# Fused attention and product-key experts: group stages interleaved in one turn, with two gate buffers

**Profile.** How to read it: one execution, slowest core, us unless ns; L and a number is a source line. 1 busy time by engine, 2 the same in 40 slices (tenths; PEclk the granted TensorE clock), 3 DMA queues, 4 the chain that set the end, 5 groups by cost and what they waited for, 6 DMA issues and landing times.

```text
span 2958.7 us, 54135 instructions
## 1 busy us (share of the span) xinstructions
PE 2439.5 (82%) x16608; PEld 1700.5 (57%) x16608; DVE 2492.0 (84%) x10934; ACT 1385.2 (47%) x2359; POOL 246.0 (8%) x254
## 2 busy tenths in 40 slices
PE   5989889899989338888888888888888888888879
PEld 3444444344444237666676776666667767666667
DVE  4777778778777799999899999998999999989982
ACT  3878778788788322332423423324234133232331
POOL 0000000000000011010110110101101101011010
PEclk9999999999999759889898998898989988989979
DMA  5000000000010000000000000000000000000000
GB/s 153 5 1 4 1 5 4 1 4 4 1 61 1 4 1 1 9 8 2 9 1 9 9 2 9 8 2 9 1 9 9 2 9 8 2 9 2 7 8 4
DMA packets 36414, 29.65 MB, mean 10 GB/s; under 512 B 22256, under 2 KB 35568, under 8 KB 35824
## 3 DMA queue, kind: packets, MB, share of 16 engines
q1 hardware_dynamic: 36080, 25.73, 2.8%
HBM read 21.53 MB, written 4.19 MB: 9 GB/s over the span
## 4 chain that ended last, share of the span: by engine, by line
PE 43%; DVE 40%; issue 8%; ACT 4%; DVEq 3%; DMA 1%; SPq 0%; ACTq 0%; POOL 0%; POOLq 0%
PE pair L891 11%; PE pair L970 8%; PE pair L872 8%; PE pair L982 7%; DVE hot_p L751 6%; DVE hot_w L755 5%; DVE sc L643 3%; DVE best_at L647 3%; DVE chunks L804 3%; PE pair L1016 3%; DVE best_at L641 2%; DVE hot_f L749 2%; DVE best L645 2%; PE pair L957 2%; DVEq L585 2%
## 5 line engine op out<-in xcount | busy, mean ns | idle before, releaser
L891 PE MATMUL pair<-qT,gates 128*128 128x512 f32 (+3 forms) x1536 | 612.7, 526 | 103.6 <-DVE low_now L586 102.0
L982 PE MATMUL pair<-wup_sb,chunks 128*128 128x256 f32 x2048 | 511.4, 394 | 130.7 <-DVE chunks L804 95.6
L458 ACT ACTIVATE chunks<-pair 128x512 f32<-128x512 f32 x256 | 153.1, 598 | 965.8 <-PE pair L970 965.6
L982 PEld LDWEIGHTS pair<-wup_sb,chunks 128*128 128x128 f32 x2048 | 389.0, 195 | 242.6 <-DVE chunks L804 131.3
L970 PE MATMUL pair<-xnT,wdT 128*128 (+1 forms) x2048 | 489.0, 382 | 0.0
L891 PEld LDWEIGHTS pair<-qT,gates 128*128 128x128 f32 x1536 | 252.4, 196 | 357.0 <-issue 191.5
L586 DVE CUSTOM_DVE_ANT_0 masked<-pair,sign 128x512 f32<-128x512 f32 (+7 forms) x512 | 388.3, 758 | 67.4 <-issue 0.5
L401 ACT ACTIVATE masked<-masked,low_now 128x512 f32<-128x512 f32 (+7 forms) x512 | 396.0, 773 | 82.5 <-DVE low_now L586 69.8
L970 PEld LDWEIGHTS pair<-xnT,wdT 128*128 128x128 f32 x2048 | 386.7, 191 | 66.3 <-issue 17.7
L444 ACT ACTIVATE gates<-pair 128x512 f32<-128x512 f32 x256 | 270.8, 1058 | 267.6 <-PE pair L957 267.3
L957 PE MATMUL pair<-hot_w,hot_p 80*128 80x32 f16 x8192 | 253.5, 181 | 165.2 <-DVE hot_w L755 164.4
(11 more groups left out here) (115 smaller groups left out, 2817.3 us busy)
## 6 DMA issues: line engine op xcount, KB each, us to landing
gates<-in_L_attn_inputs_dram SPq DMA_DIRECT2D x4, 1024.0 KB, 9.5
wup_sb<-in_L_ffn_W_down_dram SPq DMA_DIRECT2D x1, 4096.0 KB, 18.5
wup_sb<-in_L_ffn_W_up_dram SPq DMA_DIRECT2D x1, 4096.0 KB, 12.3
x_in<-in_L_attn_inputs_dram SPq DMA_DIRECT2D x16, 256.0 KB, 2.8
out_dram<-y SPq DMA_DIRECT2D x16, 256.0 KB, 2.2
wvu_sb<-in_L_attn_WV_up_dram SPq DMA_DIRECT2D x1, 1024.0 KB, 18.9
wvd_sb<-in_L_attn_WV_down_dram SPq DMA_DIRECT2D x2, 512.0 KB, 18.9
wqk<-in_L_attn_WQ_dram SPq DMA_DIRECT2D x16, 64.0 KB, 2.2
```

Of the source, the lines that this page charges most:

```text
L891: last = nc.tensor.matmul(pair[k][:, c + at:c + at + m], kz[:, odd, h, i * P:(i + 1) * P], qT[:, odd, i * P + at:i * P + at + m], start=Tr ...
L982: last = nc.tensor.matmul(pair[3][:, j * 512:j * 512 + E], gated[:, s % 2, f % UNIT, j * P:(j + 1) * P], wup_sb[:, f, :], start=(f == 0), ...
```

**Timings so far.**

- median of 3 runs: 2954.29 us (2953.64 to 2960.71)
- the profiled execution, own time: 2960.49 us
- its span: 2958.7 us
- TensorE matmul busy: 2439.5 us (82%)
- VectorE busy: 2492.0 us (84%)
- ScalarE busy: 1385.2 us (47%)
- GpSimd busy: 246.0 us (8%)
- chain that ended last, by engine: PE 43%, DVE 40%, issue 8%, ACT 4%

**Reference program.**

```python
xn = _layernorm(x)
s = attn_ref(xn, WQ, WK, WV_down, WV_up)         # xn + mean over heads of V
g = _silu(ffn_ref(xn, Wq, bq, K1, K2, W_up, W_down))
return x + s * g

# in ffn_ref
s1 = jnp.einsum('bshd,nd->bshn', q1, K1)
s2 = jnp.einsum('bshd,nd->bshn', q2, K2)
v1, i1 = jax.lax.top_k(s1, TOPK)
v2, i2 = jax.lax.top_k(s2, TOPK)
all_scores = (v1[..., :, None] + v2[..., None, :]).reshape(B, S, N_HEADS, TOPK * TOPK)
all_indices = (i1[..., :, None] * N_SQRT + i2[..., None, :]).reshape(B, S, N_HEADS, TOPK * TOPK)
vals, best = jax.lax.top_k(all_scores, TOPK)
expert_idx = jnp.take_along_axis(all_indices, best, axis=-1)
scores = jax.nn.softmax(vals, axis=-1)
h = jnp.einsum('bsd,bshkd->bshk', x, W_down[expert_idx])
h = jax.nn.gelu(h) * scores
out = jnp.einsum('bshk,bshkd->bsd', h, W_up[expert_idx])
```

**Change tried.** One turn now has 32 steps in which three groups are under way: the experts of g, the gates of g+1 (one-hot chunks at the steps of `HOT_AT`, token gates one step later) and the selection of g+2. There are two gate buffers; the second lies in the memory of `xnT`, whose content is first stored to DRAM and then loaded per group into `xe` and `xq`. The look-up of codes through GpSimd is gone: VectorE makes 27 masked copies of the candidate codes (`pick`), and TensorE sums and transposes them against an f16 identity (`codes`); the split into high and low bits is done on the transposed codes. Each chunk's one-hots are one comparison of 2560 elements and one product of 1024, where they were two comparisons (2048 and 512) and two products of 512. PSUM is allotted anew: values, queries and key scores share `pair[0]`, codes and gates `pair[1]`, activations `pair[2]`, and `pair[3]` holds the sums of the experts and of the values. A turn without experts fills the pipeline, and the last two turns have no selection, and neither selection nor gates.

```diff
 SIDE = 2
+PARTS = NP // LOW + 1
...
+KEYS_FROM, KEYS_PER_CHUNK, SUMS_PER_CHUNK, PICKS_PER_CHUNK = 6, 13, 10, 7
+PICK_CHUNKS = -(-CAND // PICKS_PER_CHUNK)
+OUT_AT, WEIGH_AT, SPLIT_AT, HALVE_AT = 1, 2, 5, 6
+HOT_AT = (6, 8, 11, 13, 16, 18, 19, 20, 21, 23, 24, 25, 27, 28, 29, 30)
+SCORES_AT, CODES_AT, WEIGHTS_AT, TAKE_AT, EXP_AT = (4, 2), (1, 2, 3, 4), 4, 5, 29
+VALUES_AT, SCALE_AT, TURN_AT, RAISE_AT = ((12, 13, 14, 15), (21, 21, 22, 22)), (19, 23), (20, 24), (22, 26)
+NORM_AT, DELTA_AT = 29, 31
...
         ident_b = sb("ident_b", [P, P], BF16)
+        ident_h = sb("ident_h", [P, P], F16)
         triangle = sb("triangle", [P, P], BF16)
+        gates_of = [gates, xnT[:, :, :].rearrange("p c t -> p (c t)").rearrange("p (f t) -> p f t", f=LOW)]
...
-                sp.wait_ge(y_ready, g * GTILES)
...
+            def turn(g, odd):
+
                 sp.dma_start(x_in[:, :, :], x_groups[bass.ds(g, 1), :, :, :].rearrange("g p j d -> p (g j) d")
                              ).then_inc(xin_loaded, 16)
-                sp.wait_ge(y_ready, g * GTILES + GTILES)
+                if not isinstance(g, int) or g + 1 < GROUPS:
+                    sp.wait_ge(h_psum, g * UNITS)
+                    sp.sem_inc(load_begun, 1)
+                    sp.dma_start(xe[:, 1 - odd, :, :], kept[1:, :, :, :][bass.ds(g, 1), :, :, :].rearrange("g p c t -> p (g c) t")
+                                 ).then_inc(xe_loaded, 16)
+                if not isinstance(g, int) or g + 3 < GROUPS:
+                    load_queries_input(g, 3)
+                sp.wait_ge(y_ready, g + 1)
+                sp.sem_inc(load_begun, 1)
...
-            def group_input(g):
-                pool.wait_ge(v_psum, g * GTILES)
-                nc.gpsimd.tensor_copy(xg[:, :, :], xnT[:, :, bass.ds(g * GT, GT)]).then_inc(xg_ready, 1)
-
-            def candidate_codes(n):
-
-                for k in range(LOOKUPS):
-                    rows = slice(k * HITS // TOPK, (k + 1) * HITS // TOPK)
-                    pool.wait_ge(hit_ready, n * LOOKUPS + k + 1)
-                    nc.gpsimd.tensor_tensor(
-                        hit_code[:, k % 2, :, :].rearrange("p c (h k) -> p h k c", k=TOPK),
-                        hit[:, k % 2, :, :].rearrange("p c (h k) -> p h k c", k=TOPK),
-                        code[:, rows, :].rearrange("p h (o c) -> p h o c", o=1).broadcast_to([P, HITS // TOPK, TOPK, CAND]),
-                        ALU.mult).then_inc(hit_coded, 1)
...
+                    act.wait_ge(keys_picked, m)
+                nc.scalar.activation(fqT[:, k, :], pair[0][:, k * GT:(k + 1) * GT], ACT.Identity,
+                                     bias=fb_sb[:, k:k + 1]).then_inc(fq_taken, 1)
+
+            def take_key_scores(g, m, at):
+                act.wait_ge(sc_psum, m * GTILES + at + 1)
+                if at == 0 and g is not None:
+                    act.wait_ge(y_ready, g)
+                j = (1, 0)[at]
+                nc.scalar.copy(sc[:, j, :, :, :].rearrange("p h s k -> p (h s k)"), pair[0][:, :]).then_inc(sc_taken, 1)
+
+            def exponentiate(m):
+                act.wait_ge(top_ready, m + 1)
                 nc.scalar.activation(top_w[:, :, :], top_w[:, :, :], ACT.Exp).then_inc(weights_exp, 1)
 
             def take_codes(n):
+
                 act.wait_ge(selT_psum, n + 1)
-                for k in range(2):
-                    nc.scalar.copy(selT[:, k, :], pair[1][0:CODES, k * GT:(k + 1) * GT]).then_inc(selT_taken, 1)
-                nc.scalar.mul(selT[:, 2, :], pair[1][0:CODES, 2 * GT:3 * GT], W_SCALE).then_inc(selT_taken, 1)
-
-            def take_gates(n, u):
+                nc.scalar.mul(weightT[:, :, 0, :], pair[1][0:CODES, 512:512 + GT].rearrange("q (v t) -> q v t", t=SIDE), W_SCALE
+                              ).then_inc(selT_taken, 1)
+                act.wait_ge(code_split, n + 1)
+                nc.scalar.copy(codeT[:, :, 0:PARTS - 1, :], code_i[1].rearrange("q (v o t) -> q v o t", o=1, t=SIDE)
+                               .broadcast_to([CODES, GT // SIDE, PARTS - 1, SIDE])).then_inc(selT_taken, 1)
+                nc.scalar.copy(codeT[:, :, PARTS - 1, :], code_i[2].rearrange("q (v t) -> q v t", t=SIDE)).then_inc(selT_taken, 1)
+
+            def take_gates(n, par, u):
                 act.wait_ge(gates_psum, n * SUBS + u + 1)
                 at = u % 2 * 512
-                nc.scalar.mul(gates[:, :, u * SUB:(u + 1) * SUB].rearrange("p f t -> p t f"),
+                nc.scalar.mul(gates_of[par][:, :, u * SUB:(u + 1) * SUB].rearrange("p f t -> p t f"),
                               pair[1][:, at:at + SUB * LOW].rearrange("p (t f) -> p t f", f=LOW), 1.0 / W_SCALE
...
+            def turn(g, odd, builds, selects, experts=True):
+
+                for f in range(LOW):
+                    if f == 0 and experts and (not isinstance(g, int) or g > 0):
+                        gate_product(g - 1)
+                    if f == 0 and selects:
+                        for k in range(QH // 2):
+                            take_expert_queries(g, g + 2, k)
+                    s = f // UNIT + 2
+                    if f % UNIT and s < UNITS and experts:
+                        gelu(g, s)
+                    elif f % UNIT and s >= UNITS and builds:
+                        gelu(g + 1, s - UNITS)
+                    if selects and f in SCORES_AT:
+                        take_key_scores(g if experts else None, g + 2, 1 - SCORES_AT.index(f))
+                    if builds and f == TAKE_AT:
+                        take_codes(g + 1)
+                    if builds and f - 1 in HOT_AT:
+                        take_gates(g + 1, 1 - odd, HOT_AT.index(f - 1))
+                    if experts and f in TURN_AT:
+                        take_values(g, TURN_AT.index(f))
+                    if selects and f == EXP_AT:
+                        exponentiate(g + 2)
+
+            for k in range(QH // 2):
+                take_expert_queries(None, 0, k)
+            for at in range(GTILES):
...
+            turn(GROUPS - 2, 0, True, False)
+            turn(GROUPS - 1, 1, False, False)
+            gate_product(GROUPS - 1)
 
 
...
+            def pair_codes():
+
+                nc.vector.tensor_scalar(at_t[:, 0, :, :].rearrange("p k r -> p r k"), best_at[:, :, 0, 0:TOPK],
+                                        float(KEYS), -float(CODE_MID), ALU.mult, ALU.add)
+                nc.vector.tensor_copy(at_t[:, 1, :, :].rearrange("p k r -> p r k"), best_at[:, :, 1, 0:TOPK])
+                pair_up(cand, best)
+                dve.drain()
+                at = 0
+                for a in range(5):
+                    c = COUNTS[a]
+                    nc.vector.tensor_tensor(code[:, at:at + c, :], at_t[:, 0, a:a + 1, :].broadcast_to([P, c, ROWS]),
+                                            at_t[:, 1, 0:c, :], ALU.add)
+                    at += c
+                nc.vector.tensor_tensor(code[:, at:CAND, :], at_t[:, 0, 5:TOPK, :],
+                                        at_t[:, 1, 0:1, :].broadcast_to([P, 5, ROWS]), ALU.add)
+
+            def pick(c):
+
+                return nc.vector.scalar_tensor_tensor(
+                    out=picked(c).rearrange("p (r k) -> p r k", k=TOPK), in0=at_h[:, :, :], scalar=float(c),
+                    in1=code[:, c, :].rearrange("p (r o) -> p r o", o=1).broadcast_to([P, ROWS, TOPK]),
+                    op0=ALU.is_equal, op1=ALU.mult)
...
                     dve.drain()
-                if f == 0:
-                    dve.wait_ge(sc_taken, n * GTILES + GTILES)
+                if f == KEYS_FROM:
...
                     for k in range(k, min(k + KEYS_PER_CHUNK, 5 * 2 * ROWS)):
-                        best_keys(k)
-                elif f == sums_from:
-                    nc.vector.tensor_scalar(at_f[:, :, 0, :], best_at[:, :, 0, 0:TOPK], float(KEYS), None, ALU.mult)
-                    nc.vector.tensor_copy(at_f[:, :, 1, :], best_at[:, :, 1, 0:TOPK])
...
-                    nc.vector.tensor_copy(chosen_i[:, 0, :], chosen[:, :])
+
+            def pick_some(n, q):
+
+                if q == 0:
                     dve.drain()
-                    nc.vector.tensor_scalar(chosen_i[:, 1, :], chosen_i[:, 0, :], 5, None, ALU.logical_shift_right)
-                    nc.vector.tensor_scalar(chosen_i[:, 2, :], chosen_i[:, 0, :], LOW - 1, None, ALU.bitwise_and)
-                    dve.drain()
-                    nc.vector.tensor_copy(sel[:, 0:2, :, :].rearrange("p n r k -> p n (r k)"), chosen_i[:, 1:3, :])
-                elif f == picked_from + 2:
-
-                    dve.wait_ge(weights_exp, n + 1)
...
+            def weigh(n):
+
+                dve.wait_ge(weights_exp, n + 1)
+                nc.vector.reduce_sum(w_sum[:, 0, :], top_w[:, :, :], axis=AX_X)
+                dve.drain()
+                nc.vector.reciprocal(w_sum[:, 1, :], w_sum[:, 0, :])
+                dve.drain()
+                nc.vector.tensor_tensor(sel[:, :, :], top_w[:, :, :],
```

(237 more changed lines are left out.)

367 lines of the change are left out of this document (153 added, 214 removed).

**Predicted.** Two loads of about 100 us (VectorE, TensorE) bound a turn of 106 us. 2954 - (15 x 118 + 42) + (83 + 14 x 106 + 87) = 2796 us, plus 4 us store: 2800 us, range 2730 to 2890.

**Outcome.** Change in run time: +1.8%.

The changed kernel takes 3006.88 us (median of 4 runs, 3003.75 to 3011.14) against 2953.97 us: a ratio of 1.0176, 95% interval 1.0155 to 1.0196. It is slower by 53 us.

What follows compares the result with a forecast made beforehand.

Steps and rivals of the forecast that it cites:

- VectorE's load falls from 109 to about 98 us a turn.: Whole turn: VectorE loses the look-up (15.6 us), gains picks (7 to 9 us), saves on one-hots; 109 to about 98 us.
- the forecast size: Selection on VectorE: 27 picks of 160 elements at 0.24 to 0.32 us each, 7 to 9 us a turn.
- 3.3 us of the fall: One-hots on VectorE: 32 fewer instructions save 4.8 us a turn, of which some 1.5 us return as exposed latency.
- The fixed 0.15 us of each instruction: One-hots on VectorE: fixed part of about 0.15 us, from 418 ns at 512 and 1218 ns at 2048 elements.
- TensorE's load is about 102 us a turn.: Whole turn: TensorE, busy for 99 us, gains 54 small matmuls (2 to 5 us), loses four transposes; about 102 us.
- The waits for one-hots can be covered by expert matmuls.: Gates: the 10 us a turn that TensorE waits for one-hots can be covered by expert matmuls.
- Two loads of about 100 us, coupled in 32 steps, give a turn of about 106 us.: Full turn: VectorE and TensorE loads, in 32 in-order steps, give about 106 us; fourteen such turns replace full ones.
- The filling turn takes 83 us, the turn without selection 87 us.: Pipeline ends: filling turn without experts about 83 us where a 42 us gate stage stood; turn without selection about 87 us.
- the forecast's other terms: Whole kernel, beside the 14 full turns: 2954 - (15 x 118 + 42), plus 83 and 87, and some 4 us for a store.
- The strongest way to slower: uneven steps, a turn of 118 us, 2970 us.: Interleaved turn: in-order waits from uneven steps cost over 18 us a turn, giving about 2970 us; slower had 0.07.

**Why the prediction was wrong.**

The prediction was 2800 us, in a range of 2730 to 2890 us, with 0.90 on faster. The measured time is 3006.88 us, 1.8% slower than before.

**The main cause.** The turn did not get shorter: 118.1 us before, 118.0 us after where the loop does not jump, 120.25 us on average. The work that left VectorE had not been setting the time where it stood, and after the interleaving the turn follows, step by step, the slower of two engines that are loaded unevenly, not the larger of their totals. In the kernel before, the look-up that the change removes stood in steps in which TensorE was already full: 26.2 of 26.7 us. Leaving half of the look-up out of the kernel before, 7.8 us of VectorE a turn, left the turn at 118.12 us against 118.09 us. With the new operations put into the old two-stage order, VectorE's work in those steps fell from 24.0 to 13.6 us and the kernel took 2968.55 us, 0.4% more than before. In the old gate stage, where VectorE does set the pace, the fused one-hots saved nothing: 2.13 us a chunk in place of 2.14. The interleaving then made a turn of 58 us that VectorE mostly sets (key selection and one-hots, TensorE busy for 42) and 60 us that TensorE sets (values, queries, key scores, code sums, VectorE busy for 44). That is 118 us again. Taken over pairs of steps, the slower engine's busy time adds up to 113.7 us; most of the other 4.4 us is a wait of 2.5 us at steps 6 and 7, where VectorE cannot make the first one-hot until ScalarE has copied the codes and TensorE is not full either.

**What made it slower, not just equal.** Two costs. The loop over two turns jumps back five times at a place where TensorE has no slack: 3.5 us of idle, then the 16 query matmuls at a granted clock of 0.55, 6.62 us in place of 3.70; a turn with the jump takes 124.2 us, one without 118.1. With the loop written out the kernel took 2971.24 us, 36 us less. (The kernel before jumps as well, once a turn, with some 2.7 us of TensorE idle in a stretch in which VectorE is busy for 46.2 of 47.4 us; it was not run with its loop written out.) And the pipeline is one stage deeper: from the last group's first one-hot to the end it takes 152.8 us, where it was 115.3, with TensorE busy for 143.4 us of it; no run was made to shorten that. The start gives 21 us back (9.5 + 11.7). By the two traces: 30.3 + 37.5 - 21.2 = 46.6 us.

Point by point:

- *VectorE's load falls from 109 to about 98 us a turn.* Right in the sum, 98.3 us, with luck in its terms. The picks were near the forecast size: one takes 319 ns alone and 245 ns in a row (59.5 us for 243). But 3.3 us of the fall were to come from fewer one-hot instructions, and none of it did: a chunk's one-hots took 2.14 us in the old form and 2.13 in the new. The fixed 0.15 us of each instruction was worked out from durations, and for about 0.08 us of it the next of the four old instructions was already under way; in the fused pair the product has to wait for the comparison. The swap of the look-up for the picks made up for it, with 10.4 us (24.0 to 13.6).
- *TensorE's load is about 102 us a turn.* About right: it is busy for 102.1 of 118.1 us in a turn without a jump, some of that at the lower clock.
- *The waits for one-hots can be covered by expert matmuls.* The wait did go, from 9.8 to 1.4 us a turn. It came back as the wait of the expert matmuls for VectorE's product with the gates, 13.6 us a turn where it was 6.2.
- *Two loads of about 100 us, coupled in 32 steps, give a turn of about 106 us.* This is the step that failed. The turn took 120.25 us, and 14 x 14.25 = 200 us are nearly all of the 207 us between 2800 and 3007 us. The totals were right and say nothing on how they fall: where VectorE has little to do, at steps 4 and 5, it has 1.5 us in 8.3, because the selection stands behind the key scores of the same turn; where it has much, TensorE idles. The program has two buffers each for the activations and the products with the gates, so neither engine can run far ahead; that more of them would help was not tested.
- *The filling turn takes 83 us, the turn without selection 87 us.* Right, within some ten us: with the measured turn of 120.25 us the forecast's other terms give 3000 us, against 3007. With a turn of 118 us they give 2968 us, so fill and drain alone were enough to lose once the turn did not shrink.
- *The strongest way to slower: uneven steps, a turn of 118 us, 2970 us.* That is what happened, with the jumps on top; the kernel with its loop written out is at 2971 us. The mechanism had been named, and slower was given a chance of 0.07 and the same time 0.03. The windows of the kernel before, taken over the steps of the look-up and not over the whole stage, would have shown it beneath a full TensorE.

**How far the model goes.** The same ten products on VectorE, 6.9 us a turn, cost 7.4 us a turn in steps 9 to 15 (3115.17 us) and 3.2 us in steps 0 to 4 (3054.15 us): there 4.6 us in turns without a jump and 0.6 us in those with one. Spreading the key selection over 16 steps in place of 13 and starting some of the values' work later, with no work taken away, won 2.2 us a turn (2972.78 us). These fit the pairs of steps in which the work stands, and no engine's total. Leaving out 5.8 us of TensorE's late work won 1.3 us a turn (2979.62 us). Here the sum over pairs of steps, as a model, is wrong by more than half: by it 3.4 us should have been won. In two of these pairs neither engine was then full (5.93 and 6.06 of 6.73 us; 6.84 and 3.46 of 7.58 us), so waits from one engine to the next inside a pair, through ScalarE too, count as well.

The Trainium skill, Perfetto Trace Analysis, section Optimization Strategy, says that where a kernel has several regimes with different limiting engines, "performance may be improved by interleaving those regimes". Here the waits of the old second regime did go, and the turn stayed at 118 us. The Trainium skill, Perfetto Trace Analysis, section Identifying the Most-Contended Engine, advises to optimise the engine with the highest occupancy first. VectorE had it over the turn, with 109 of 118 us, and 7.8 us off it moved the turn by 0.03 us. That section of the Trainium skill judges TensorE by the share of its peak work or by its weight loads, not by the matmuls' busy time. In the 26.7 us in which the look-up stands the weight loads are busy for 22.8 us, VectorE is for 24.0 us, and the matmuls are for 26.2 us. The measurement decides for the matmuls here, and against reading a whole stage by occupancy.

What stays open: no run shows what an interleaved turn with level steps would reach. A fully levelled order was not tried, nor were deeper buffers between the engines, nor the kernel before with its loop written out.

**What to carry to other kernels.**

Before crediting work taken off a busy engine, look at the windows of the very steps in which it stands: if the other engine is full there, the saving is zero, whatever the shares of the whole stage are (here 0.03 us for 7.8 us of work). Before crediting a fused instruction, look at the starts of the old ones and not at their durations, which overlap. Before interleaving stages, write down both engines' work for each step and sum the larger of the two. Here that sum (113.7 us) was much nearer to the turn (118.1 us) than the larger total (102.1 us), and waits between engines come on top. The added stage of depth was paid at the end, with 37.5 us. It may pay to put a loop's jump where the critical engine waits anyway; no run here moved one.

**What the runs showed of the hardware.**

- A jump at the end of a loop whose body is two turns left TensorE idle for 3.5 us with nothing in the profile to wait for; written out, the kernel lost these gaps (no wait of that kind in 1600 to 2700 us, five of 3.5 us on average before) and gained 36 us.
- After most gaps of 3 to 5 us TensorE's granted clock was at the lower of its levels, 1.2 GHz, for the work behind the gap: eight matmuls of `mix` took 3.78 us at a granted clock of 0.50 behind a gap of 3.3 us, and 1.99 us at 1.00 behind one of 0.6 us. It was not so after each: behind another gap of 3.3 us, at 2059.87 us, the clock was 1.00 for the next 1.3 us. In the half that VectorE mostly sets the mean clock was 0.83, and TensorE still had idle time there; the 16 queries behind a jump took 2.9 us more on TensorE's own stretch.

```profile
2015.32 3.78 PE L1045 MATMUL pair<-wup_sb,chunks 128*128 128x256 f32 x8 [3.31 <-DVE chunks L837]
...
2022.86 1.99 PE L1045 MATMUL pair<-wup_sb,chunks 128*128 128x256 f32 x8 [0.62 <-DVE chunks L837]
```

- VectorE instructions that did not need the one just ahead started some 0.08 us before the end of the one ahead (L749 at 2017.17 us for 0.42 us, L751 at 2017.51 us), so four instructions took 2.14 us where two larger ones took 2.13 us.
